# Key preparation of a four-layer cross-attention decoder: two square buffers, two key banks in turn, and the keys' low parts stored from GpSimd's queue

## The chip, the cores and the metric

One core of a Trainium2 chip runs the whole kernel. The metric is the time of one execution on the device in microseconds (us). Three executions of the kernel before took 3119.62, 3122.69 and 3124.01 us; the median is 3122.69 us. The smaller the better.

## The reference, cut to what matters

The model is a stack of four cross-attention and feed-forward layers. The stage that is changed prepares the keys and values of the first attention (L0) out of 6404 context rows of 128 numbers, and sums of the context that a later layer (L2) uses.

```python
def _L0_xattn_ref(q, k, v, Wq, bq, Wk, bk, Wv, bv, Wo, bo):   # k = v = ctx_1024, 6404 x 128
    qh = (q @ Wq + bq).reshape(B, Lq, H, D).transpose(0, 2, 1, 3)          # H = 16 heads of D = 8
    kh = (k @ Wk + bk).reshape(B, k.shape[1], H, D).transpose(0, 2, 1, 3)
    vh = (v @ Wv + bv).reshape(B, v.shape[1], H, D).transpose(0, 2, 1, 3)
    att = jnp.einsum('bhqd,bhkd->bhqk', qh, kh) * scale
    att = jax.nn.softmax(att, axis=-1)
    y = jnp.einsum('bhqk,bhkd->bhqd', att, vh)
...
x = x + jnp.tanh(g_xattn[0]) * _L0_xattn_ref(_layernorm(x, axis=-1), ctx_1024, ctx_1024, ...)
```

## The kernel before, in words

After constants and weights are set up, a preparation goes through the context in 17 tiles (`NTILE`) of 384 rows (`TC` = 3 chunks of 128, `TW` = 384). Then come sweeps over the keys for the attentions, which fill nearly all of the time. A tile m passes these stations, each an instruction or a few on one engine:

- SP loads the rows into one of four buffers `c_in` (`load_ctx`, L1572).
- TensorE (PE) turns them into PSUM bank 0 (`rows`, L2064); ScalarE (ACT) copies them to `c_T[m % 2]` (`rows`, L1896), here called the copy of tile m. GpSimd (POOL) stores that copy to `turned_context` (L1830).
- PE multiplies `c_T` by the key weights into PSUM bank 1 + m % 2 (L2079): K(m).
- ACT writes the high part of the keys, rounded to fp32r, to `kparts2[m % 2]` (L1885), and their squares to `ksq` (L1886). VectorE (DVE) writes the low part, which is the keys less the high part (L2328): low(m).
- SP stores both parts to `key_pieces`, each in two halves of 64 partitions (L1591): four transfers of 96 KB for a tile.
- PE sums the squares by head (`norms`, L2072), multiplies values (L2089) and adds to a Gram matrix (L2093); DVE adds the values' bias (L2321) and takes the largest norm (`longest`, L2333).

The order is written out by hand: each engine runs its own program, and the waits on semaphores join them. In PE's program one step is: K(m), turning tile m + 1, norms of tile m - 1, values of m, Gram of m. In DVE's: values of m, largest norm of m - 1, low(m). In ACT's: high part of m, squares of m, copy of m + 1. In SP's: two stores of the high part, a context load, two stores of the low part. Steps 1 to 12 run in hardware loops of four steps on PE, DVE and POOL, where addresses and counts are held in registers; 13 to 16 are written out (`TAIL`). SP loops over steps 1 to 8, and ACT has no loop.

Three of the waits matter here. PE begins K(m) only when low(m - 1) is done, though that low part was read from the other bank:

```python
if not first:
    pe.wait_ge(k_low, at(j, off, 1, 0))
te.matmul(PS[:, 1 + b, 0:TW], wk[:, 0, :], c_T[b], ...)
```

ACT writes the high part of m only when the four stores of tile m - 2 have landed (`buffer_out(act, k_out, ...)`), and when the norms of m - 1 have read the only square buffer. ACT copies tile m only when the values of m - 2 have been multiplied and the store of `c_T` of tile m - 2 has landed:

```python
act.wait_ge(v_ps, at(j, off, 1, -1))
buffer_out(act, ct_out, 16, j, off)
sc.activation(c_T[off % 2], PS[:, 0, 0:TW], ACT.Copy).then_inc(ct_ready, 1)
```

Of the kernel before, what the change touches and what calls it, by code (L numbers as in the profile page):

```python
# [122 lines left out]
def flamingo_decoder(nc, t, out, ks, v_scr, q_scr, m_scr, row_scr):  # L123

    with ExitStack() as ctx:
# [128 lines left out]
        gram_ps = sem("gram_ps")  # L254
        kn_ps = sem("kn_ps")
        kn_ev = sem("kn_ev")
        ct_out = [sem(f"ct_out{b}") for b in range(2)]
        later_k_out = [sem(f"later_k_out{b}") for b in range(2)]
        later_v_out = [sem(f"later_v_out{b}") for b in range(2)]
        v_in = sem("v_in")  # L260
# [1228 lines left out]
        USES = [(NTILE + 1) // 2, NTILE // 2]  # L1489
        STORES = 16 * PARTS * 2  # L1490
        KEYS_OUT = [STORES * u for u in USES]
        ROUNDS = (NTILE - 1) // UNROLL - 1
        TAIL = range(ROUNDS * UNROLL + 1, NTILE)

# [49 lines left out]
        def later_sp(sp, a, q):  # L1544
# [9 lines left out]
            if kind == "values":  # L1554
                sp.dma_start(v_scr[:, TC * j:TC * j + TC, a - 1, :], v_later[j % 2].rearrange("p c h v -> p c (h v)")).then_inc(later_v_out[j % 2], 16)
                if j + 2 < NTILE:
                    later_load(sp, j + 2)

        def buffer_out(eng, done, per, j, off):

            if j is not None:
                eng.wait_ge(done[off % 2], j * (UNROLL // 2 * per) + off // 2 * per)
            elif off >= 2:
                eng.wait_ge(done[off % 2], off // 2 * per)
# [3 lines left out]
        def _(sp):  # L1568
# [16 lines left out]
            def k_step(j, off, ahead=TC):  # L1585

                b = off % 2
                for c, done in enumerate((k_act, k_low)):
                    sp.wait_ge(done, at(j, off, 1, 1))
                    for e in range(2):  # L1590
                        sp.dma_start(key_scr[bass.ds(at(j, off, TC, 0), TC), 0, e, c].rearrange("c d t k -> (d t) c k"),  # L1591
                                     kparts2[b][HALF * e:HALF * e + HALF, c, :, 0, :].bitcast(F32)).then_inc(k_out[b], 16)
                    if ahead and c == 0:
                        sp.wait_ge(gram_mm, at(j, off, 1, 1))
                        load_ctx(j, off + UNROLL, ahead)

            k_step(None, 0)
            with sp.Fori(0, ROUNDS - 1) as j:
# [6 lines left out]
            for a in range(3):  # L1605
# [26 lines left out]

                first = SWEEPS[4 * a]
                for b in range(2):
                    sp.wait_ge(k_out[b], KEYS_OUT[b] + (STORES if a > 1 else 0))
                    if a:
                        sp.wait_ge(later_k_out[b], KEYS_OUT[b] * a)
                sp.wait_ge(rows_out, ROWS_OUT)
# [13 lines left out]
                with sp.If(need_max > 0):  # L1652
                    home = first.buf(0)
                    if a == 1:
                        for b in range(2):
                            sp.wait_ge(k_out[b], KEYS_OUT[b] + STORES)
                    sp.wait_ge(kr_in[home], KEYS_IN * (first.uses(0) + 1))
                    for hh in range(2):
                        q0 = 4 * hh * (NC + (NT if a == 1 else 0))
                        if hh:  # L1660
                            sp.wait_ge(mx_ps[a], q0)
                        load_keys(home, 0, hh, mx_in[a])
                        with sp.Fori(1, NC) as c:
                            sp.wait_ge(mx_ps[a], q0 + 4 * c)
                            load_keys(home, c, hh, mx_in[a])
                        for c in range(NC, NC + (NT if a == 1 else 0)):
                            sp.wait_ge(mx_ps[a], q0 + 4 * c)
                            load_keys(home, c, hh, mx_in[a])
# [14 lines left out]
                if a < 2:  # L1683
                    if a == 0:
                        sp.wait_ge(gram_mm, NTILE)
                        for b in range(2):
                            sp.wait_ge(ct_out[b], 16 * USES[b])
                    else:
                        sp.wait_ge(v_ev, NTILE + len(LATER_ITEMS))
                    for j in range(2):  # L1690
                        later_load(sp, j)
# [8 lines left out]
                for c in range(TC, first.n):  # L1700
                    sp.wait_ge(s_ready, first.groups + 4 * (c - TC) + 4)
                    if c == FULL:
                        for b in range(2):
                            sp.wait_ge(k_out[b], KEYS_OUT[b] + STORES)
                    load_keys(first.buf(c), c if c < FULL else c + 1, 0, kr_in[first.buf(c)])
                    if c - TC < 8:
                        load_left_keys((c - TC) // 4, (c - TC) // 2 % 2, (c - TC) % 2)
                    elif c - TC < 12:
                        load_left_strip((c - TC - 8) // 2, (c - TC) % 2)
                    elif c - TC < 12 + H:  # L1710
                        load_left_values(c - TC - 12)
                    later_stores(first, c)
                    if c == FULL - 1:
                        later_stores(first, None)
# [50 lines left out]
        def _(pool):  # L1765
# [61 lines left out]
            def k_step(j, off):  # L1827

                pool.wait_ge(ct_ready, at(j, off, 1, 1))
                g.dma_start(ct_scr[bass.ds(at(j, off, 1, 0), 1), :, :].rearrange("o p k -> p (o k)"), c_T[off % 2]).then_inc(ct_out[off % 2], 16)  # L1830

            k_step(None, 0)
            with pool.Fori(0, ROUNDS) as j:
# [32 lines left out]
        def _(act):  # L1866
# [10 lines left out]
            def k_step(j, off, first=False, last=False):  # L1877

                b = off % 2
                buffer_out(act, k_out, STORES, j, off)  # L1880
                act.wait_ge(k_ps, at(j, off, 1, 1))
                if not first:
                    act.wait_ge(kn_ps, at(j, off, 1, 0))
                keys = PS[:, 1 + b, 0:TW]
                sc.activation(kparts2[b][:, 0, :, 0, :], keys.rearrange("p (c k) -> p c k", c=TC), ACT.Identity, bias=bqk[:, 1, 0:1])  # L1885
                sc.activation(ksq[:, 0, :], keys, ACT.Square, bias=bqk[:, 1, 0:1]).then_inc(k_act, 1)  # L1886
                if not last:
                    rows(j, off + 1, first)

            def rows(j, off, first=False):  # L1890

                act.wait_ge(ct_ps, at(j, off, 1, 1))
                if not first:
                    act.wait_ge(v_ps, at(j, off, 1, -1))
                    buffer_out(act, ct_out, 16, j, off)
                sc.activation(c_T[off % 2], PS[:, 0, 0:TW], ACT.Copy).then_inc(ct_ready, 1)  # L1896

            rows(None, 0, True)
# [74 lines left out]
            for a in range(3):  # L1973
# [3 lines left out]
                if ATT[a] == "L1":  # L1977
                    for i in range(2):
                        act.wait_ge(k_ps, NTILE + i + 1)
                        if i == 0:  # L1980
                            for b in range(2):
                                act.wait_ge(k_out[b], KEYS_OUT[b])
                                act.wait_ge(later_k_out[b], KEYS_OUT[b])
                        sc.activation(xk_part(i, 0), PS[:, 4 + i, :], ACT.Copy)
                        sc.activation(ksq[:, :, :].rearrange("p a k -> p (a k)")[:, cols(i)], PS[:, 4 + i, :], ACT.Square).then_inc(k_act, 1)
                if a < 2:
                    for i in range(2):
                        act.wait_ge(q_ps, 2 * a + i + 1)
                        if a == 0 and i == 0:
                            act.wait_ge(ct_out[1], 16 * USES[1])  # L1990
                        sc.activation(q_parts[:, 0, cols(i)], PS[:, 2 + i, :], ACT.Identity, bias=bqk[:, 0, a:a + 1])
                        sc.activation(qsq[:, cols(i)], PS[:, 2 + i, :], ACT.Square, bias=bqk[:, 0, a:a + 1]).then_inc(q_act, 1)
                    for u in range(0, QU, 2):
# [57 lines left out]
        def _(pe):  # L2051
# [15 lines left out]
            def norms(j, off, first=False):  # L2067

                pe.wait_ge(k_act, at(j, off, 1, 1))
                if not first:  # L2070
                    pe.wait_ge(kn_ev, at(j, off, 1, 0))
                te.matmul(PS[0:32, 7, 0:TW], head_of[:, :], ksq[:, 0, :], start=True, stop=True).then_inc(kn_ps, 1)  # L2072

            def k_step(j, off, first=False, last=False, before_last=False):
                b = off % 2
                pe.wait_ge(ct_ready, at(j, off, 1, 1))
                if not first:
                    pe.wait_ge(k_low, at(j, off, 1, 0))
# [229 lines left out]
        def _(dve):  # L2308
# [9 lines left out]
            def k_step(j, off, first=False):  # L2318
# [3 lines left out]
                                b5[:, 0, :].rearrange("p (h d) -> p h d", h=H).unsqueeze(1).to_broadcast([P, TC, H, HD]), ALU.add).then_inc(v_ev, 1)  # L2322
                if not first:
                    longest(j, off - 1)
                buffer_out(dve, k_out, STORES, j, off)
                dve.wait_ge(k_act, at(j, off, 1, 1))
                keys = PS[:, 1 + b, 0:TW].rearrange("p (c k) -> p c k", c=TC)
                v.scalar_tensor_tensor(kparts2[b][:, 1, :, 0, :], keys, bqk[:, 1, 0:1], kparts2[b][:, 0, :, 0, :], ALU.add, ALU.subtract).then_inc(k_low, 1)  # L2328

# [27 lines left out]
            for a in range(3):  # L2357
# [19 lines left out]
                if ATT[a] == "L1":  # L2377
                    for i in range(2):
                        dve.wait_ge(k_act, NTILE + i + 1)
                        if i == 0:  # L2380
                            for b in range(2):
                                dve.wait_ge(k_out[b], KEYS_OUT[b])
# [90 lines left out]

                if a == 1:
                    for b in range(2):
                        dve.wait_ge(k_out[b], KEYS_OUT[b] + STORES)
# [41 lines left out]
```

## Time and profile before

| What | Value |
|---|---|
| median of three runs | 3122.69 us (3119.62 to 3124.01) |
| profiled execution, its own time | 3128.37 us |
| its span, first to last instruction | 3126.4 us |
| PE busy | 3009.3 us (96%) |
| ACT busy | 2522.6 us (81%) |
| DVE busy | 494.3 us (16%) |
| POOL busy | 205.8 us (7%) |

The profiled execution took 5.7 us more than the median of the runs, and 2.0 us of it lie outside the span. The page divides the span into 40 slices of 78 us; PE is busy nine tenths and more in nearly all of them. The preparation is the first slice and the beginning of the second: PE is at five tenths in the first, and the DMA engines, at six tenths, are busier there than anywhere else.

### The profile page before, as it was taken

Reading aid. Unit: us, or ns where it says so; the run is one execution under the profiler, and the core shown is the slowest. Engines: PE = TensorE matmul, PEld = TensorE weight load, DVE = VectorE, ACT = ScalarE, POOL = GpSimd, SP = SyncE. Lnnn points to the kernel's source line nnn. Section 1 sums busy time; section 2 is a strip of 40 time slices with the busy share of each in tenths; the row PEclk is TensorE's granted clock in tenths of the full one; section 3 lists DMA queues with packets and bytes.
Section 4 is the critical chain, followed back from the end, with each engine's and each line's share of the span. In section 5 each row is a group of like instructions: output and inputs, shape, how many; then the busy total and the mean of one; then the engine's idle time right before and its main releaser. Section 6 shows DMA issues by size and latency. Waiting matters only on the chain.

```text
span 3126.4 us, 54830 instructions
## 1 busy us (share of the span) xinstructions
PE 3009.3 (96%) x18636; PEld 1138.3 (36%) x18636; DVE 494.3 (16%) x1341; ACT 2522.6 (81%) x2892; POOL 205.8 (7%) x732
## 2 busy tenths in 40 slices
PE   5899999999989799999999999899899999999999
PEld 3333333323333523333333334666522222322256
DVE  2310010000122501100111013644300000100012
ACT  2699999999933299999999997322399999999963
POOL 3000000000000000000000001100000000000000
PEclk9899999999989999999999999999899999999999
DMA  6222121111240012112211124010011111111110
GB/s 161 65 63 74 47 68 52 37 37 57 62 105 0 14 53 64 60 58 73 66 37 39 53 66 124 21 46 1 3 37 37 37 37 46 54 38 36 37 39 8
DMA packets 166931, 157.25 MB, mean 50 GB/s; under 512 B 20776, under 2 KB 121628, under 8 KB 166748
## 3 DMA queue, kind: packets, MB, share of 16 engines
q1 hardware_dynamic: 159776, 149.27, 16.0%
q0 software_dynamic: 1088, 3.34, 0.3%
q8 instruction: 130, 2.13, 0.3%
q10 hardware_dynamic: 5884, 2.08, 0.3%
q14 instruction: 53, 0.43, 0.0%
HBM read 121.89 MB, written 32.91 MB: 50 GB/s over the span
## 4 chain that ended last, share of the span: by engine, by line
PE 92%; DVE 4%; issue 1%; SPq 1%; ACT 1%; POOL 1%; DMA 0%; ACTq 0%; DVEq 0%; POOLq 0%
PE PS L2243 40%; PE PS L2262 31%; PE PS L754 5%; PE PS L739 5%; PE PS L741 2%; PE PS L1050 2%; PE PS L1036 1%; PE PS L1513 1%; PE PS L1510 1%; SPq L1591 1%; PE PS L1037 0%; PE PS L1085 0%; PE PS L2223 0%; PE PS L2156 0%; PE PS L2229 0%
## 5 line engine op out<-in xcount | busy, mean ns | idle before, releaser
L2018 ACT ACTIVATE probs<-PS 128x1024 f32<-128x1024 f32 x2496 | 2283.2, 1234 | 41.7 <-PE PS L2262 36.7
L2243 PE MATMUL PS<-probs,vr 128*32 128x512 f32 (+1 forms) x9984 | 1327.4, 604 | 1.9 <-DVE accs L2488 1.9
L2262 PE MATMUL PS<-qs,kr 35*128 35x512 f32 (+2 forms) x4992 | 1067.2, 482 | 8.8 <-ACT probs L2018 3.4
L2262 PEld LDWEIGHTS PS<-qs,kr 35*128 35x128 f32 x4992 | 449.1, 184 | 1187.3 <-ACT probs L2018 819.1
L1849 POOL COPY vr<-vs 128x72 f32 (+1 forms) x624 | 157.8, 253 | 2694.6 <-PE PS L2243 2473.8
L777 ACT ACTIVATE probs<-PS 128x512 f32<-128x512 f32 x192 | 114.5, 598 | 272.0 <-PE PS L739 143.9
L2243 PEld LDWEIGHTS PS<-probs,vr 128*32 128x32 f32 x9984 | 197.3, 108 | 339.5 <-issue 272.2
L754 PEld LDWEIGHTS PS<-wide,probs 128*128 128x128 f32 x1280 | 151.5, 194 | 17.5 <-issue 16.7
L754 PE MATMUL PS<-wide,probs 128*128 128x128 f32 x1280 | 153.8, 277 | 0.5 <-DVE kf L812 0.5
L2488 DVE COPY accs<-PS 128x512 f32<-128x512 f32 x12 | 8.3, 692 | 782.8 <-PE PS L2229 782.8
L739 PE MATMUL PS<-xT,wide 128*128 128x512 f32 x224 | 106.7, 594 | 1.0 <-DVE probs L796 1.0
L997 ACT ACTIVATE probs<-PS,cols_w 128x512 f32<-128x512 f32 x48 | 32.8, 687 | 72.4 <-PE PS L1037 72.4
L1529 DVE TENSOR_SCALAR kparts<-PS,bqk 128x384 fp32r<-128x384 f32 x34 | 21.0, 618 | 362.3 <-PE PS L1510 362.3
L1538 DVE TENSOR_REDUCE kmax<-PS 32x1 f32<-32x384 f32 x34 | 18.8, 553 | 305.2 <-PE PS L1516 305.2
L812 DVE SCALAR_TENSOR_TENSOR kf<-PS,egate,kf 128x128 f32<-128x128 f32 x176 | 49.5, 344 | 106.7 <-PE PS L754 106.4
L1535 DVE TENSOR_TENSOR kf<-PS,b 128x384 f32<-128x384 f32 x34 | 19.0, 558 | 289.3 <-PE PS L1513 289.3
L739 PE MATMUL PS<-h_T,wide 128*128 128x512 f32 x128 | 60.2, 594 | 0.0
L796 DVE TENSOR_TENSOR probs<-probs,PS 128x512 f32<-128x512 f32 x64 | 44.0, 688 | 97.3 <-ACT probs L777 97.2
L1050 PE MATMUL PS<-probs,wide 128*128 128x512 f32 x96 | 54.7, 652 | 2.7 <-DVE probs L958 2.7
L739 PEld LDWEIGHTS PS<-xT,wide 128*128 128x128 f32 x224 | 39.5, 190 | 43.8 <-issue 30.4
L1036 PE MATMUL PS<-xT,wide 128*128 128x512 f32 x96 | 51.1, 615 | 2.0 <-ACT wide L990 2.0
L741 PE MATMUL PS<-xT,wide 128*128 128x512 f32 x96 | 49.0, 592 | 0.0
(313 smaller groups left out, 1203.2 us busy)
## 6 DMA issues: line engine op xcount, KB each, us to landing
kr<-key_pieces SPq DMA_DIRECT2D x1248, 64.0 KB
key_pieces<-kparts SPq DMA_DIRECT2D x172, 96.0 KB, 2.8
kr<-mask_strips SPq DMA_DIRECT2D x624, 4.0 KB
values<-kf SPq DMA_DIRECT2D x34, 216.0 KB, 4.1
vs<-values SPq DMA_DIRECT2D x2, 3672.0 KB, 16.9
c_T<-turned_context SPq DMA_DIRECT2D x18, 192.0 KB, 4.1
key_pieces<-probs SPq DMA_DIRECT2D x32, 96.0 KB, 3.2
c_in<-turned_context SPq DMA_DIRECT2D x16, 192.0 KB, 4.2
```

The lines of the kernel that those rows point to most:

```text
L739: last = te.matmul(PS[:, b, :], up_of(i, x_e, c), hT[:, cols(h)], start=True, stop=True)
L741: last = te.matmul(PS[:, 2 + b, :], swiglu_at(x_e, 1)[:, P * c:P * c + P], hT[:, cols(h)], start=True, stop=True)
L754: last = te.matmul(PS[:, bank, j * P:j * P + P], moe_hid[r % 2][:, 512 * c + P * j:512 * c + P * j + P], down_of(i, expert_of(i, h, e), c) ...
L777: nc.scalar.activation(moe_hid[r % 2][:, 512 * c:512 * c + 512], PS[:, bank_of(m, r, c), :], m.func).then_inc(h_act, 1)
L796: v.tensor_tensor(o, o, PS[:, 2 + bank_of(m, r, c), :], ALU.mult).then_inc(h_mul, 1)
L812: last = v.scalar_tensor_tensor(moe_acc[:, P * n:P * n + P], o, g, moe_acc[:, P * n:P * n + P], ALU.mult, ALU.add)
L1036: te.matmul(PS[:, u % 2, :], fw1[net][:, P * c:P * c + P], xT[:, cols], start=True, stop=True)
L1050: last = te.matmul(o, fw2[net][:, D * c:D * c + D], hid[u % 4], start=(c == 0), stop=False)
L1849: g.tensor_copy(dst, vs[:, bass.ds(c, 1), h0:h0 + H // 2, :].rearrange("p o h v -> p (o h) v")).then_inc(v_copied, 1)
L2018: sc.activation(prob[n % RING][:, :, q0:], PS[:, bank:bank + 2, q0:], ACT.Exp, scale=SCALE).then_inc(p_ready, 1)
L2243: last = te.matmul(PS[32 * j:32 * j + 32, 7, q0:], vr[s.buf(c)][:, at_v:at_v + 32], prob[(n + j // 2) % RING][:, j % 2, q0:], start=fresh, ...
L2262: last = te.matmul(o, kr[b][own, p, :], qs[own, T8 // 2 * s.hh + p, 512 * s.qh + q0:512 * s.qh + 512], start=True, stop=True)
```

## The change

PE waits before K(m) for low(m - 2) instead of low(m - 1). The squares get two buffers, `ksq[:, b, :]`, and ACT makes them from the high part in SBUF and not from PSUM, after the copy of the next tile and not before it; a semaphore `k_high` tells SP and DVE that the high part is there. The stores of the low part move from SP's queue to POOL's, behind the store of `c_T` of the same tile. They and that store count on one semaphore, `pool_out`, three transfers for a tile. ACT's copy of tile m, which waited for the store of `c_T` of tile m - 2, now waits for all three of that tile. SP's program for a step is: two stores of the high part, a context load. Later waits on the old counters are rewritten to the new ones.

```diff
+        HIGH_STORES = 16 * 2
+        POOL_STORES = 16 * 3
...
             def k_step(j, off, ahead=TC):
 
                 b = off % 2
-                for c, done in enumerate((k_act, k_low)):
-                    sp.wait_ge(done, at(j, off, 1, 1))
-                    for e in range(2):
-                        sp.dma_start(key_scr[bass.ds(at(j, off, TC, 0), TC), 0, e, c].rearrange("c d t k -> (d t) c k"),
-                                     kparts2[b][HALF * e:HALF * e + HALF, c, :, 0, :].bitcast(F32)).then_inc(k_out[b], 16)
-                    if ahead and c == 0:
-                        sp.wait_ge(gram_mm, at(j, off, 1, 1))
-                        load_ctx(j, off + UNROLL, ahead)
+                sp.wait_ge(k_high, at(j, off, 1, 1))
+                for e in range(2):
+                    store_keys(sp, j, off, e, 0).then_inc(k_out[b], 16)
+                if ahead:
+                    sp.wait_ge(gram_mm, at(j, off, 1, 1))
+                    load_ctx(j, off + UNROLL, ahead)
...
                 pool.wait_ge(ct_ready, at(j, off, 1, 1))
-                g.dma_start(ct_scr[bass.ds(at(j, off, 1, 0), 1), :, :].rearrange("o p k -> p (o k)"), c_T[off % 2]).then_inc(ct_out[off % 2], 16)
+                g.dma_start(ct_scr[bass.ds(at(j, off, 1, 0), 1), :, :].rearrange("o p k -> p (o k)"), c_T[off % 2]).then_inc(pool_out[off % 2], 16)
+                pool.wait_ge(k_low, at(j, off, 1, 1))
+                for e in range(2):
+                    store_keys(g, j, off, e, 1).then_inc(pool_out[off % 2], 16)
...
                 b = off % 2
-                buffer_out(act, k_out, STORES, j, off)
+                buffer_out(act, k_out, HIGH_STORES, j, off)
                 act.wait_ge(k_ps, at(j, off, 1, 1))
-                if not first:
-                    act.wait_ge(kn_ps, at(j, off, 1, 0))
                 keys = PS[:, 1 + b, 0:TW]
-                sc.activation(kparts2[b][:, 0, :, 0, :], keys.rearrange("p (c k) -> p c k", c=TC), ACT.Identity, bias=bqk[:, 1, 0:1])
-                sc.activation(ksq[:, 0, :], keys, ACT.Square, bias=bqk[:, 1, 0:1]).then_inc(k_act, 1)
+                sc.activation(kparts2[b][:, 0, :, 0, :], keys.rearrange("p (c k) -> p c k", c=TC), ACT.Identity, bias=bqk[:, 1, 0:1]).then_inc(k_high, 1)
                 if not last:
                     rows(j, off + 1, first)
+                if not first:
+                    act.wait_ge(kn_ps, at(j, off, 1, -1))
+                act.wait_ge(k_high, at(j, off, 1, 1))
+                sc.activation(ksq[:, b, :].rearrange("p (c k) -> p c k", c=TC), kparts2[b][:, 0, :, 0, :].bitcast(F32), ACT.Square).then_inc(k_act, 1)
...
                 if not first:
                     act.wait_ge(v_ps, at(j, off, 1, -1))
-                    buffer_out(act, ct_out, 16, j, off)
+                    buffer_out(act, pool_out, POOL_STORES, j, off)
                 sc.activation(c_T[off % 2], PS[:, 0, 0:TW], ACT.Copy).then_inc(ct_ready, 1)
...
-                te.matmul(PS[0:32, 7, 0:TW], head_of[:, :], ksq[:, 0, :], start=True, stop=True).then_inc(kn_ps, 1)
+                te.matmul(PS[0:32, 7, 0:TW], head_of[:, :], ksq[:, off % 2, :], start=True, stop=True).then_inc(kn_ps, 1)
...
                 if not first:
-                    pe.wait_ge(k_low, at(j, off, 1, 0))
+                    pe.wait_ge(k_low, at(j, off, 1, -1))
...
-                buffer_out(dve, k_out, STORES, j, off)
-                dve.wait_ge(k_act, at(j, off, 1, 1))
+                buffer_out(dve, pool_out, POOL_STORES, j, off)
+                dve.wait_ge(k_high, at(j, off, 1, 1))
```

The first place is ACT's program in steps 2 and 3. `kparts` and `probs` are the two homes of `kparts2`, `c_T` and `accs` the two of `c_T`; the names in brackets are the semaphores waited for. Before:

```order
L1885 ACTIVATE kparts<-PS,bqk 128x3x128 [waits kn_ps,k_ps,k_out0]
L1886 ACTIVATE ksq<-PS,bqk 128x384
L1896 ACTIVATE accs<-PS 128x384 [waits ct_out1,v_ps,ct_ps]
...
L1885 ACTIVATE probs<-PS,bqk 128x3x128 [waits kn_ps,k_ps,k_out1]
L1886 ACTIVATE ksq<-PS,bqk 128x384
```

With the change, the same two steps of ACT read:

```order
L1895 ACTIVATE kparts<-PS,bqk 128x3x128 [waits k_ps,k_out0]
L1909 ACTIVATE accs<-PS 128x384 [waits pool_out1,v_ps,ct_ps]
L1901 ACTIVATE ksq<-kparts 128x384 [waits k_high,kn_ps]
...
L1895 ACTIVATE probs<-PS,bqk 128x3x128 [waits k_ps,k_out1]
L1909 ACTIVATE c_T<-PS 128x384 [waits pool_out0,v_ps,ct_ps]
```

The squares moved behind the copy of the next tile, and the copy's wait is on `pool_out`, which also counts the stores of a low part.

The second place is POOL's program for the first steps (0, and 1 and 2 in the loop). Before:

```order
L1830 DMA turned_context<-c_T 128x384 [waits ct_ready]
...
L1830 ISA [waits ct_ready]
L1830 DMA turned_context<-accs 128x384
L1829 REGISTER_ALU
L1830 ISA [waits ct_ready]
```

With the change:

```order
L1839 DMA turned_context<-c_T 128x384 [waits ct_ready]
L1566 DMA key_pieces<-kparts 64x3x128 [waits k_low]
L1566 DMA key_pieces<-kparts 64x3x128
...
L1839 ISA [waits ct_ready]
L1839 DMA turned_context<-accs 128x384
L1566 ISA [waits k_low]
L1566 DMA key_pieces<-probs 64x3x128
L1566 ISA
L1566 DMA key_pieces<-probs 64x3x128
```

POOL's queue, which held one store for a tile, now holds three, with a second wait between them; the constants that POOL builds at the start stay ahead of the first.

## Rows read from the trace of the kernel before

**Rows 1.** Windows of the preparation: length, busy time by engine, clock, DMA share, GB/s

```profile
core 0: us, PE busy (x) PEld busy (x) DVE busy (x) ACT busy (x) POOL busy (x), PEclk, DMA share, GB/s
27.00:43.00 16.00, 9.27 (x44) 6.29 (x45) 5.18 (x12) 4.42 (x9) 2.32 (x5) 0.76 0.76 198
43.00:66.00 23.00, 16.18 (x101) 12.03 (x101) 7.98 (x16) 8.16 (x18) 2.71 (x5) 1.00 0.73 201
66.00:80.00 14.00, 9.32 (x57) 6.69 (x56) 6.06 (x14) 4.75 (x11) 2.17 (x4) 1.00 0.81 221
80.00:99.00 19.00, 13.62 (x70) 9.32 (x70) 13.35 (x53) 5.36 (x11) 1.63 (x3) 0.91 0.56 136
```

**Rows 2.** Timeline of PE, K(m) of steps 2, 5, 14, 15, 16 (start, us)

```profile
31.39 1.62 PE L2079 MATMUL PS<-c_T,wk 128*128 128x384 f32 x2 [12.92 <-DVE probs L2328]
46.56 0.91 PE L2079 MATMUL PS<-accs,wk 128*128 128x384 f32 x2 [2.22 <-DVE kparts L2328]
84.14 0.88 PE L2079 MATMUL PS<-c_T,wk 128*128 128x384 f32 x2 [1.12 <-DVE probs L2328]
89.32 1.56 PE L2079 MATMUL PS<-accs,wk 128*128 128x384 f32 x2 [2.17 <-DVE kparts L2328]
94.95 0.88 PE L2079 MATMUL PS<-c_T,wk 128*128 128x384 f32 x2 [1.05 <-DVE probs L2328]
```

**Rows 3.** Timeline of PE and DVE, step 11 and the head of step 12

```profile
71.64 0.88 PE L2079 MATMUL PS<-accs,wk 128*128 128x384 f32 x2 [1.17 <-DVE kparts L2328]
...
73.82 0.83 PE L2093 MATMUL PS<-accs 128*128 128x129 f32 x6
...
74.14 0.56 DVE L2321 TENSOR_TENSOR vs<-PS,b 128x384 f32 x1 [2.65 <-PE PS L2089]
74.62 0.53 DVE L2333 TENSOR_REDUCE kmax<-PS 32x384 f32 x1
75.08 0.60 DVE L2328 SCALAR_TENSOR_TENSOR probs<-PS,bqk,probs 128x384 fp32r<-128x384 f32 x1
...
75.83 0.88 PE L2079 MATMUL PS<-c_T,wk 128*128 128x384 f32 x2 [1.17 <-DVE probs L2328]
```

**Rows 4.** Waits between 27 and 99 us: who for whom, us, times, longest

```profile
PE PS L2079 <- DVE probs L2328: 21.0, 8, 12.9
ACT probs L1885 <- DMA key_pieces<-probs: 11.4, 4, 3.1
PE PS L2079 <- DVE kparts L2328: 10.1, 7, 2.2
ACT kparts L1885 <- DMA key_pieces<-kparts: 10.1, 3, 4.6
```

**Rows 5.** Timeline of ACT, PE, POOL: copies of tiles 0, 12, 13 and what follows them

```profile
9.97 0.49 ACT L1896 ACTIVATE c_T<-PS 128x384 f32<-128x384 f32 x1
...
10.61 1.62 PE L2079 MATMUL PS<-c_T,wk 128*128 128x384 f32 x2 [6.08 <-ACT c_T L1896]
...
26.41 0.74 POOL L1830 DMA_DIRECT2D turned_context<-c_T  x1
...
74.19 0.49 ACT L1896 ACTIVATE c_T<-PS 128x384 f32<-128x384 f32 x1
...
75.33 0.54 POOL L1830 DMA_DIRECT2D turned_context<-c_T  x1 [3.64 <-ACT c_T L1896]
...
78.37 0.49 ACT L1896 ACTIVATE accs<-PS 128x384 f32<-128x384 f32 x1
...
79.16 0.54 POOL L1830 DMA_DIRECT2D turned_context<-accs  x1 [3.29 <-ACT accs L1896]
```

**Rows 6.** SP's key stores: issue times, then landings issued in 27:43, 43:66, 66:80, 80:100

```profile
L1591 SPq DMA_DIRECT2D key_pieces<-kparts x36: 595/612/981, 13.5 to 99.3; - x36
L1591 SPq DMA_DIRECT2D key_pieces<-probs x32: 595/614/2101, 29.1 to 95.5; - x32
...
DMA to landing us min/median/max: 3.0/4.4/6.4
...
DMA to landing us min/median/max: 2.4/3.1/3.5
...
DMA to landing us min/median/max: 2.5/3.4/4.4
...
DMA to landing us min/median/max: 2.3/2.3/3.3
```

**Rows 7.** POOL's stores of the copy: issue time, then landings of 13:29 and 43:66

```profile
L1830 POOL DMA_DIRECT2D turned_context<-accs x8: 542/542/547, 27.2 to 87.5; - x8
...
DMA to landing us min/median/max: 2.5/3.6/4.8
...
DMA to landing us min/median/max: 2.9/3.2/3.8
```

**Rows 8.** Timeline of SP's queue: two stores in its loop, four outside

```profile
53.14 1.43 SPq L1591 DMA_DIRECT2D key_pieces<-probs  x2
...
82.68 2.74 SPq L1591 DMA_DIRECT2D key_pieces<-probs  x4
```

**Rows 9.** Timeline of DVE: low(2) and low(14)

```profile
36.40 0.59 DVE L2328 SCALAR_TENSOR_TENSOR kparts<-PS,bqk,kparts 128x384 fp32r<-128x384 f32 x1
...
88.58 0.60 DVE L2328 SCALAR_TENSOR_TENSOR kparts<-PS,bqk,kparts 128x384 fp32r<-128x384 f32 x1
```

More of the change, by code:

```diff
@@ L256, in flamingo_decoder @@
         kn_ev = sem("kn_ev")
-        ct_out = [sem(f"ct_out{b}") for b in range(2)]
+        pool_out = [sem(f"pool_out{b}") for b in range(2)]
+        k_high = sem("k_high")
         later_k_out = [sem(f"later_k_out{b}") for b in range(2)]
@@ L1491, in flamingo_decoder @@
         KEYS_OUT = [STORES * u for u in USES]
+        HIGH_STORES = 16 * 2
+        HIGH_OUT = [HIGH_STORES * u for u in USES]
+        POOL_STORES = 16 * 3
+        POOL_OUT = [POOL_STORES * u for u in USES]
         ROUNDS = (NTILE - 1) // UNROLL - 1
@@ L1557, in later_sp, with store_keys @@
                     later_load(sp, j + 2)
+        def store_keys(eng, j, off, e, c):
+            return eng.dma_start(key_scr[bass.ds(at(j, off, TC, 0), TC), 0, e, c].rearrange("c d t k -> (d t) c k"),
+                                 kparts2[off % 2][HALF * e:HALF * e + HALF, c, :, 0, :].bitcast(F32))
         def buffer_out(eng, done, per, j, off):
@@ L1634, in _ @@
                 for b in range(2):
-                    sp.wait_ge(k_out[b], KEYS_OUT[b] + (STORES if a > 1 else 0))
+                    sp.wait_ge(k_out[b], HIGH_OUT[b] + (STORES if a > 1 else 0))
+                    sp.wait_ge(pool_out[b], POOL_OUT[b])
                     if a:
@@ L1655, in _ @@
                         for b in range(2):
-                            sp.wait_ge(k_out[b], KEYS_OUT[b] + STORES)
+                            sp.wait_ge(k_out[b], HIGH_OUT[b] + STORES)
                     sp.wait_ge(kr_in[home], KEYS_IN * (first.uses(0) + 1))
@@ L1686, in _ @@
                         for b in range(2):
-                            sp.wait_ge(ct_out[b], 16 * USES[b])
+                            sp.wait_ge(pool_out[b], POOL_OUT[b])
                     else:
@@ L1703, in _ @@
                         for b in range(2):
-                            sp.wait_ge(k_out[b], KEYS_OUT[b] + STORES)
+                            sp.wait_ge(k_out[b], HIGH_OUT[b] + STORES)
                     load_keys(first.buf(c), c if c < FULL else c + 1, 0, kr_in[first.buf(c)])
@@ L1981, in _ @@
                             for b in range(2):
-                                act.wait_ge(k_out[b], KEYS_OUT[b])
+                                act.wait_ge(k_out[b], HIGH_OUT[b])
+                                act.wait_ge(pool_out[b], POOL_OUT[b])
                                 act.wait_ge(later_k_out[b], KEYS_OUT[b])
@@ L1989, in _ @@
                         if a == 0 and i == 0:
-                            act.wait_ge(ct_out[1], 16 * USES[1])
+                            act.wait_ge(pool_out[1], POOL_OUT[1])
                         sc.activation(q_parts[:, 0, cols(i)], PS[:, 2 + i, :], ACT.Identity, bias=bqk[:, 0, a:a + 1])
@@ L2381, in _ @@
                             for b in range(2):
-                                dve.wait_ge(k_out[b], KEYS_OUT[b])
+                                dve.wait_ge(k_out[b], HIGH_OUT[b])
+                                dve.wait_ge(pool_out[b], POOL_OUT[b])
                                 dve.wait_ge(later_k_out[b], KEYS_OUT[b])
@@ L2475, in _ @@
                     for b in range(2):
-                        dve.wait_ge(k_out[b], KEYS_OUT[b] + STORES)
+                        dve.wait_ge(k_out[b], HIGH_OUT[b] + STORES)
                 for s in SWEEPS[4 * a:4 * a + 4]:
```

## The prediction

> **What bounds the kernel now.** Everything that the change touches lies in the preparation, before the sweeps; the sweeps keep their instructions, so their time cancels. I read the views in this order: windows of the preparation, to see whether one resource is full; PE's timeline, for the pace; one step of PE and DVE, for what sets it; the waits, for what else is held up; last the issue and landing times of the stores, because the change moves those.
>
> The windows show that nothing is full [rows 1]: between 27 and 99 us PE is busy 48.4 of 72 us, ACT 22.7, POOL 8.8, and the DMA engines are at 0.56 to 0.81. So the stage is bound by a chain of waits. K(m) is the mark to count by: K(2) starts at 31.39 and K(16) at 94.95 [rows 2], 63.56 us for 14 steps. One step shows the ring [rows 3]: K(11) starts at 71.64, PE works to 74.65 (3.01 us), DVE adds the values, takes the norm and ends low(11) at 75.68, which is 4.04 us after K(11) began, and 0.15 later K(12) starts, released by that low part. A step takes 4.19 us, 1.17 of them PE's idle time. All fifteen starts of K in this stretch are waits for a low part [rows 4]. ACT waits 21.5 us in seven places for stores of keys to land [rows 4], beside that ring.
>
> **The change part by part.** The sum is made against the profiled execution, 3128.4 us, which is 5.7 above the median of the runs; the median gets the same difference.
>
> *K(m) no longer waits for low(m - 1).* This breaks the 4.19 ring. If nothing else bound, a step would go down to PE's own 3.01 us, 1.18 less, some 17 us over 14 steps. What is late next decides.
>
> *The copy of tile m now waits for the low stores of tile m - 2.* This wait is new, and it lies ahead of K(m). It closes a ring over two steps: low(m - 2) ends; POOL issues two stores one after the other; the second lands; ACT copies tile m; K(m); low(m). Its terms:
>
> 1. K(m) to the end of low(m): 4.04 [rows 3]. It doesn't get shorter, because low(m) still stands behind the values of m and a norm on DVE, and these behind PE's order.
> 2. End of low(m - 2) to POOL's first issue. POOL's store of `c_T` starts 0.65 after the copy's end in the loop (74.68 to 75.33) and 0.30 in the part written out (78.86 to 79.16) [rows 5]. Of the seven even tiles 2 to 14 only the last is outside the loop: 0.65.
> 3. Issue of one low store on POOL, not in the trace. The nearest row on the same queue is the store of `c_T`, 128 rows of 1536 bytes, 0.54 [rows 7]; the nearest of the same shape is SP's, median 0.61 [rows 6]. In proportion to the pieces (64 x 3 = 192 against 128) POOL's would be 0.81. I take 0.70, between these; 0.54 is the low end, and the high end is SP's slowest issue, 2.10 [rows 6].
> 4. Between the two issues 0.20, as on SP in its loop (1.43 for two of 0.61), 0.1 outside (2.74 for four) [rows 8].
> 5. Landing of the second store from its issue. POOL's stores of 192 KB land like SP's of 96 KB in the same stretch: 3.2 against 3.1 [rows 7, 6]. I take SP's medians by stretch: 4.4, 3.1, 3.1, 3.4, 3.4, 2.3, 2.3 for the stores of tiles 2, 4, ... 14 [rows 6], together 22.0. The lower bound is the fastest, 2.3; the upper 6.4.
> 6. The copy, 0.49, and 0.15 until K starts [rows 5].
>
> Without landing that is 4.04 + 0.65 + 0.70 + 0.20 + 0.64 = 6.23. From K(2) to K(16) there are seven such pairs of steps: 43.6 + 22.0, less 0.45 for the last one outside the loop, 65.15. Step 2 ran at the low clock (K took 1.62, not 0.88) and needed 5.60 to the end of low(2), 1.56 more than 4.04 [rows 2, 9]; step 14 had DVE's layer norm in front and needed 5.04, 1.00 more [rows 2, 9]. Both stay: 67.7.
>
> *The start.* POOL builds constants until 26.41 and then issues the store of `c_T` of tile 0, 0.74 [rows 5]; the two low stores of tile 0, ready long before, follow at 27.2 and 27.95. POOL's first stores land after 3.6 [rows 7], at 31.55, and K(2) begins 0.64 later, at 32.2 and not at 31.39. K(16) then starts at 32.2 + 67.7 = 99.9, against 94.95: 4.95 us later.
>
> *The clock.* With 4.7 us a step and 3.01 us of work PE idles 1.7 us and more; unevenly, since the even and the odd chain needn't be half a period apart. After an idle of 2.17 us the granted clock was at the low level in step 15 (K took 1.56), after 2.22 us in step 5 it was not (0.91) [rows 2]. I add one such step, 1.56.
>
> *What costs or gives nothing.* The squares later, from SBUF, into two buffers: norms of m - 1 start about 1.1 us after K(m), and the squares, right behind the copy, are done 0.6 after it; if that cover failed, PE would stall there by what is missing. ACT's wait for landings before the high part goes, as SP's two high stores start a whole step earlier; those waits lay beside the ring. SP's queue loses two of four stores a step; it was near the pace itself (two pairs of 1.43 and a load), and with it gone nothing else waits for SP, context loads being four tiles ahead. On POOL the three issues with their waits take 0.54 + 1.40 + 1.5, about 3.4 us of a 4.7 us step; the store of `c_T` of the next tile queues behind the low stores, and only the low stores end the wait. ACT's weight loads stand behind the squares; in front of the high part they have some 2 us before low(m) needs it. Behind the preparation the first sweep's key loads wait for the last low store, with some 10 us before the first scores need them. Steps 15, 16 and what follows K(16) I leave as they are.
>
> The sum: 4.95 + 1.56 = 6.5 us longer. 3128.4 + 6.5 = 3134.9 for an execution like the profiled one, **3129.2** for the median.
>
> **A rule against the rows.** The landing is the largest unknown. SP's 96 KB stores landed in 3.1 to 4.4 us while the DMA engines were at 0.73 to 0.81, and in 2.3 at 0.56 [rows 6, 1]. The Trainium skill, DMA: Bandwidth & Descriptors, in the section Anatomy of one DMA, fits a transfer from GpSimd's queue with 2.0 us and the bytes over 436 GB/s: 2.2 us for 96 KB. With it the eight landings would give back 8.0 us, and the estimate by that page would be 3121.2. The quiet end of the stage agrees with that rule, the busy part does not; it is weighed as the first rival, out of rows.
>
> **The rivals.** (a) *The low stores land as in the quiet stretch*, in 2.3 us, and the issue is 0.54, because the stores now leave by two queues. A pair of steps is then 8.37, K(2) starts at 30.9 (landing 2.5, the fastest of POOL's first two), and K(16) at 30.9 + 58.6 - 0.45 + 2.56 = 91.6: 3.3 us earlier, **3119.4**, faster than before. It decides at a landing of about 2.7, where a pair costs what two steps cost today with their hitches. For it: 2.3 at 80 to 100 us. Against: the same bytes move in the same stretch, and the median was 3 or more until 80 us. If step 15's low clock goes too, it is about 6 us. (b) *POOL's queue becomes the bound*: with 2.10 for an issue a pair grows by 2.8, eight times, 22.4 us: **3151.6**; with 1.1 it is 3135.6. For it: pieces of 512 bytes on a queue that so far saw long rows. Against: POOL's issues were all 0.54 to 0.74. (c) *The clock falls in every pair*, six more steps at 1.56: **3138.6**. For it: 2.17 us of idle was enough once. Against: 2.22 once was not.
>
> **How the numbers follow.** The forecast gets 0.50, with an own range of 3125 to 3133 from 0.54 to 0.81 for the issue and 0.3 us on the landings; (a) 0.20, (b) 0.15, (c) 0.15. A measurement of this kernel can tell 0.2%, 6.2 us, from no change: below 3116.4 is faster, above 3128.9 slower. Half of (a) may fall under the lower line, for its saved clock step: faster 0.10. The forecast stands at the upper line: 0.22 of it below, 0.28 above; with half of (a) and 0.04 of (b) and (c) that is 0.36 for the same, and 0.54 for slower. The range goes from 3118, just under (a), to 3143, above (c) and the milder half of (b).
>
> **What would show it.** Right: ACT's copies wait for stores of key pieces by POOL, K waits for ACT's copy and no longer for DVE, POOL's issues take about 0.7, K(16) starts near 100 us, at a pace of 4.7 us, and the sweeps are as long as before. Wrong: K at 3 to 4 us a step with PE's idle gone; or POOL busy without a gap, which is (b); or K of 1.5 us and more in many steps, which is (c).

## The result, and the profile after

The kernel got slower. In nine executions each, side by side, the changed kernel took 3135.2 us in the median (3129.7 to 3141.6) and the kernel before 3123.7 us (3119.6 to 3128.7). The ratio is 1.0037, with a 95% interval of 1.0029 to 1.0046: 11.5 us more, where 6.5 had been forecast. The profiled execution took 3134.2 us, with a span of 3132.6.

The stage is read by the same mark as before, the start of K(m). These rows are PE's timeline of the changed kernel: K of the even steps 2 to 16, and of the odd step 13 (start, us, idle time of PE before it, and its releaser).

```profile
32.76 1.65 PE L2093 MATMUL PS<-c_T,wk 128*128 128x384 f32 x2 [15.35 <-ACT c_T L1909]
43.83 1.17 PE L2093 MATMUL PS<-c_T,wk 128*128 128x384 f32 x2 [3.03 <-ACT c_T L1909]
54.30 1.39 PE L2093 MATMUL PS<-c_T,wk 128*128 128x384 f32 x2 [3.08 <-ACT c_T L1909]
65.22 1.65 PE L2093 MATMUL PS<-c_T,wk 128*128 128x384 f32 x2 [3.54 <-ACT c_T L1909]
75.73 0.91 PE L2093 MATMUL PS<-c_T,wk 128*128 128x384 f32 x2 [1.66 <-ACT c_T L1909]
86.42 1.65 PE L2093 MATMUL PS<-c_T,wk 128*128 128x384 f32 x2 [3.81 <-ACT c_T L1909]
91.81 0.98 PE L2093 MATMUL PS<-accs,wk 128*128 128x384 f32 x2
96.93 0.91 PE L2093 MATMUL PS<-c_T,wk 128*128 128x384 f32 x2 [2.01 <-ACT c_T L1909]
106.10 1.65 PE L2093 MATMUL PS<-c_T,wk 128*128 128x384 f32 x2 [3.12 <-ACT c_T L1909]
```

K(16) starts at 106.10 and not at 94.95 [rows 2], 11.15 us later, close to the 11.5 us of the whole time. The releaser is now ACT's copy in every even step, where it was DVE's low part [rows 2, 4]. The odd steps hardly wait: step 13 starts as soon as PE is through with step 12. So, from K(4) on, PE does two steps in a row and then stands for 1.7 to 3.8 us.

One pair of steps shows the new ring; the rows are from the timelines of DVE, POOL and ACT of the changed kernel, between K(12) at 86.42 and K(14) at 96.93.

```profile
91.82 0.60 DVE L2342 SCALAR_TENSOR_TENSOR kparts<-PS,bqk,kparts 128x384 fp32r<-128x384 f32 x1
...
93.09 1.27 POOL L1566 DMA_DIRECT2D key_pieces<-kparts  x2 [5.47 <-DVE kparts L2342]
...
96.39 0.49 ACT L1909 ACTIVATE c_T<-PS 128x384 f32<-128x384 f32 x1 [2.92 <-DMA key_pieces<-kparts]
```

Low(12) ends at 92.42, POOL issues two stores from 93.09 to 94.36, they land, the copy of tile 14 starts at 96.39 and K(14) 0.54 later. K(12) to the end of low(12) takes 6.00 and the rest 4.51, 10.51 us for two steps.

The waits between 27 and 112 us of the changed kernel (who for whom, us, times, longest):

```profile
PE PS L2093 <- ACT c_T L1909: 35.6, 8, 15.3
ACT c_T L1909 <- DMA key_pieces<-kparts: 29.7, 8, 4.7
```

Eight copies, those of the even tiles, wait 29.7 us for stores of low parts. ACT's waits of 21.5 us ahead of the high part [rows 4] and PE's for the low part are gone from the list.

Issue times and landings of the low stores on POOL, 27 to 112 us:

```profile
L1566 POOL DMA_DIRECT2D key_pieces<-kparts x17: 641/643/649, 27.0 to 111.6; - x17
...
DMA to landing us min/median/max: 2.2/2.9/4.7
```

An issue takes 0.64 us, and two stand back to back. The landings are in the range of SP's of the kernel before, whose medians were 2.3 to 4.4 by stretch [rows 6].

The same windows as [rows 1], of the changed kernel:

```profile
core 0: us, PE busy (x) PEld busy (x) DVE busy (x) ACT busy (x) POOL busy (x), PEclk, DMA share, GB/s
27.00:43.00 16.00, 8.04 (x36) 5.82 (x36) 5.18 (x12) 3.43 (x7) 6.12 (x11) 0.67 0.69 194
43.00:66.00 23.00, 15.54 (x73) 11.08 (x74) 6.14 (x12) 6.72 (x14) 8.38 (x15) 0.83 0.69 181
66.00:80.00 14.00, 11.55 (x56) 8.34 (x55) 4.61 (x9) 4.44 (x9) 4.15 (x7) 0.80 0.56 138
80.00:99.00 19.00, 13.17 (x65) 9.56 (x64) 8.53 (x34) 4.91 (x10) 7.42 (x12) 0.82 0.63 163
```

The column to look at is PEclk, the granted clock as a share of the full one: from 43 to 80 us it was 1.00 before and is 0.80 to 0.83 now. Up to 80 us the DMA engines have less to do in the same time.

The two profiled spans lie only 6.2 us apart, less than K(16) and the runs say. The difference is behind the stage. The sweeps began at 117.0 us in the profiled execution of the kernel before and at 128.7 in that of the changed kernel, 11.7 us later, and from there to the end of the span it was 3009.4 and 3003.9 us. The former ran its first 20 us at a granted clock of 0.50, the latter 4 us at 1.00 and then 4 us at 0.57. Why the clock differs there no run shows. The medians of the runs are what counts here.

### The profile page after: what moved, and what is told of

The parts are those of the page before. It is cut to its first block, busy times and chain, and to the rows that moved or that the text cites. A ratio compares the mean times of both kernels' runs of the same rounds, so it can differ in the third digit from the quotient of the medians.

```text
span 3132.6 us, 54869 instructions
## 1 busy us (share of the span) xinstructions
PE 3014.0 (96%) x18636; PEld 1145.3 (37%) x18636; DVE 494.2 (16%) x1341; ACT 2522.2 (81%) x2892; POOL 227.7 (7%) x766
## 4 chain that ended last, share of the span: by engine, by line
PE 92%; DVE 4%; issue 1%; DMA 1%; ACT 1%; POOL 1%; POOLq 0%; SPq 0%; DVEq 0%; ACTq 0%
PE PS L2257 39%; PE PS L2276 31%; PE PS L755 5%; PE PS L740 5%; PE PS L1051 2%; PE PS L742 2%; PE PS L1037 1%; PE PS L1518 1%; PE PS L1515 1%; DMA key_pieces<-kparts 1%; PE PS L1038 0%; PE PS L1086 0%; PE PS L2237 0%; PE PS L2170 0%; PE PS L2243 0%
## 5 line engine op out<-in xcount | busy, mean ns | idle before, releaser
L2032 ACT ACTIVATE probs<-PS 128x1024 f32<-128x1024 f32 x2496 | 2282.6, 1243 | 32.2 <-PE PS L2276 27.0
L740 PE MATMUL PS<-xT,wide 128*128 128x512 f32 x224 | 106.7, 594 | 1.0 <-DVE probs L797 1.0
L1037 PE MATMUL PS<-xT,wide 128*128 128x512 f32 x96 | 52.0, 625 | 2.0 <-ACT wide L991 2.0
L2093 PE MATMUL PS<-c_T,wk 128*128 128x384 f32 x18 | 12.6, 795 | 41.7 <-ACT c_T L1909 41.7
```

Of the source, the lines that this page charges most:

```text
L740: last = te.matmul(PS[:, b, :], up_of(i, x_e, c), hT[:, cols(h)], start=True, stop=True)
L1037: te.matmul(PS[:, u % 2, :], fw1[net][:, P * c:P * c + P], xT[:, cols], start=True, stop=True)
L2032: sc.activation(prob[n % RING][:, :, q0:], PS[:, bank:bank + 2, q0:], ACT.Exp, scale=SCALE).then_inc(p_ready, 1)
```

## The experiments

The kernel before took 3123.7, 3129.9 and 3123.4 us in the three sets of runs, so only the ratio to the kernel before of the same set is compared, and an expected time is held against the ratio times 3123.7 us. Beside it stands K(16) of the one profiled execution.

| Kernel | Ratio, 95% interval | K(16) starts at |
|---|---|---|
| before | 1 | 94.95 |
| changed | 1.0037 (1.0029 to 1.0046) | 106.10 |
| e1, copy free of the low stores | 0.9967 (0.9953 to 0.9982) | 83.28 |
| e2, banks only | 0.9984 (0.9972 to 0.9996) | 88.86 |
| e3, stores only | 1.0037 (1.0024 to 1.0050) | 103.36 |
| e4, filler | 1.0017 (1.0005 to 1.0028) | 102.02 |
| e5, e1 with the low stores on SP | 0.9970 (0.9961 to 0.9979) | 85.20 |
| e6, squares first | 1.0023 (1.0014 to 1.0032) | 106.19 |
| e7, e1 with squares first | 0.9972 (0.9961 to 0.9983) | 85.32 |
| e8, e1 with the copy's store first | 0.9960 (0.9947 to 0.9972) | 82.84 |

The theory was that the copy's wait for the low stores is the loss; the rivals were the stores on POOL's queue in themselves, and the other parts of the change.

### e1: the copy waits only for its own store

```diff
+        ct_out = [sem(f"ct_out{b}") for b in range(2)]
-        POOL_STORES = 16 * 3
+        POOL_STORES = 16 * 2
...
-                g.dma_start(ct_scr[bass.ds(at(j, off, 1, 0), 1), :, :].rearrange("o p k -> p (o k)"), c_T[off % 2]).then_inc(pool_out[off % 2], 16)
+                g.dma_start(ct_scr[bass.ds(at(j, off, 1, 0), 1), :, :].rearrange("o p k -> p (o k)"), c_T[off % 2]).then_inc(ct_out[off % 2], 16)
...
-                    buffer_out(act, pool_out, POOL_STORES, j, off)
+                    buffer_out(act, ct_out, 16, j, off)
```

> The changed kernel, but the copy of a tile waits only for the store of the copy two tiles back; the low stores count on a semaphore of their own, which only the next writer of their buffer and the later readers wait for. Theory (the loss is the copy's wait for the landing of the low stores, with PE's low clock in its wake): the waits of ACT's copy for key pieces are gone, K follows at 3.3 to 4 us a step, held by PE's own 3.0 us and POOL's three issues, K(16) starts at 80 to 90 us and not 106, and the kernel takes 3108 to 3118 us, faster than both. Rival (the low stores on POOL's queue are what costs, by their issue and their landing, whoever waits): K stays at 4.5 us a step or more, 3128 us or more.

Measured: 0.9967, which is 3113.4 us, and K(16) at 83.28. These are K(4), K(10) and K(16) of e1 from PE's timeline, and three of its waits between 27 and 112 us.

```profile
39.59 0.91 PE L2094 MATMUL PS<-c_T,wk 128*128 128x384 f32 x2 [1.85 <-ACT c_T L1910]
...
61.46 0.91 PE L2094 MATMUL PS<-c_T,wk 128*128 128x384 f32 x2 [1.18 <-ACT c_T L1910]
...
83.28 0.81 PE L2094 MATMUL PS<-c_T,wk 128*128 128x384 f32 x2
```

```profile
PE PS L2094 <- ACT c_T L1910: 15.6, 5, 11.8
...
ACT c_T L1910 <- DMA turned_context<-c_T: 7.1, 6, 1.9
ACT kparts L1896 <- DMA key_pieces<-kparts: 6.3, 3, 2.5
```

K follows at 3.84 us a step (53.76 us for 14), K takes 0.8 to 0.9 from step 3 on, and the copy's wait for low stores is gone; the 7.1 us that are left for the copies of even tiles are for `c_T`'s own store. All the stores and all the engines' work are those of the changed kernel, and 0.7% of the time, some 22 us, lies between them. The rival that the stores cost on POOL whoever waits is out.

### e2: the kernel before, with only PE's wait moved to the low part two tiles back

```diff
-                    pe.wait_ge(k_low, at(j, off, 1, 0))
+                    pe.wait_ge(k_low, at(j, off, 1, -1))
```

> The kernel before with one line changed: PE waits before K for the low part two tiles back. Theory: the ring through the low part was one of two bounds of about the same length; SP's queue with four stores and a load takes some 4.1 us a step in its loop, and ACT's high part waits for all four to land, so little is won: 3118 to 3123 us, K(16) at 90 to 95 us. Rival (the ring through the low part was the only bound, and the rest of the change spoils the gain): 3108 to 3114 us.

Measured: 0.9984, 5 us faster in the kernel before's time, and K(16) at 88.86, a little earlier than expected. The looser wait is a gain, not a cost, but only about half of that of e1. K waits for ACT's copy here, 19.9 us in six places, and ACT's high part for stores of keys, 25.7 us in nine. That these waits are the next bound fits the theory but isn't shown: e5 below has 28.3 us of them and a lower ratio.

### e3: the kernel before, with only the low stores moved to POOL and counted with the copy's store

```diff
-                for c, done in enumerate((k_act, k_low)):
...
+                sp.wait_ge(k_act, at(j, off, 1, 1))
+                for e in range(2):
+                    store_keys(sp, j, off, e, 0).then_inc(k_out[b], 16)
...
+                pool.wait_ge(k_low, at(j, off, 1, 1))
+                for e in range(2):
+                    store_keys(g, j, off, e, 1).then_inc(pool_out[off % 2], 16)
...
-                    buffer_out(act, ct_out, 16, j, off)
+                    buffer_out(act, pool_out, POOL_STORES, j, off)
```

> The kernel before with only the low stores moved to POOL's queue, counted together with the store of the copy; one square buffer, squares before the copy, and PE's wait for the low part of the tile before as they were. Theory: the new wait is the loss and needs neither the second square buffer nor the looser wait on PE; ACT's copies wait for key pieces, a pair of steps takes 9.5 to 10.5 us, 3129 to 3137 us. Rival (the squares from SBUF behind the copy, or the looser order of PE, cost the time): 3121 to 3126 us, as before.

Measured: 1.0037, the same as the whole change, though K(16) is 2.7 us earlier in the profile. K(2) and K(16) of e3:

```profile
32.85 1.65 PE L2091 MATMUL PS<-c_T,wk 128*128 128x384 f32 x2 [14.38 <-ACT c_T L1907]
...
103.36 0.88 PE L2091 MATMUL PS<-c_T,wk 128*128 128x384 f32 x2 [0.42 <-DVE probs L2340]
```

70.5 us for seven pairs, 10.07 a pair. The loss needs neither the second square buffer nor the looser order on PE. ACT's copies wait 18.4 us in 13 places for stores of low parts. K(16) waits for DVE again: in this kernel both rings are there, and now one ends last, now the other.

### e4: filler on PE in the idle time

Eight matmuls behind the Gram matmuls of each odd step, with results that nothing uses, are added to the changed kernel.

```diff
                 ins.then_inc(gram_mm, 1)
+                if off % 2:
+                    for _ in range(8):
+                        te.matmul(PS[:, 3, 0:D], wk[:, 0, :], wv5[:, 0, :], start=True, stop=True)
```

> The changed kernel with eight matmuls of weights by weights into an unused PSUM bank behind the Gram matmuls of every odd step, 2.5 us at the full clock, which nobody reads. Theory: they fill PE's idle time of 3 to 4 us before the even steps, the granted clock stays high, K of even steps takes 0.8 to 0.9 us again, K(16) starts some 6 us earlier, 3127 to 3132 us. Rival (the low clock lies beside the wait and costs nothing): 3134 us or more, with the filler's time on top where it is late.

Measured: 1.0017 where the change has 1.0037, and K(16) 4.1 us earlier. K(4), K(8), K(12), K(16) of e4:

```profile
45.82 0.91 PE L2093 MATMUL PS<-c_T,wk 128*128 128x384 f32 x2 [3.58 <-ACT c_T L1909]
...
64.95 0.91 PE L2093 MATMUL PS<-c_T,wk 128*128 128x384 f32 x2 [1.08 <-ACT c_T L1909]
...
84.40 0.91 PE L2093 MATMUL PS<-c_T,wk 128*128 128x384 f32 x2 [1.79 <-ACT c_T L1909]
...
102.02 0.91 PE L2093 MATMUL PS<-c_T,wk 128*128 128x384 f32 x2 [1.28 <-ACT c_T L1909]
```

All even K after K(2) take 0.91, as at the full clock, and the granted clock is up. These are the last three of the windows above, in the same columns, for e4:

```profile
43.00:66.00 23.00, 18.16 (x109) 14.43 (x109) 6.13 (x12) 6.74 (x14) 8.34 (x14) 0.93 0.65 182
66.00:80.00 14.00, 11.81 (x80) 9.17 (x79) 4.60 (x9) 4.94 (x10) 5.08 (x9) 1.00 0.64 167
80.00:99.00 19.00, 16.39 (x114) 13.22 (x113) 12.31 (x46) 5.84 (x12) 7.77 (x14) 1.00 0.62 161
```

More work on PE makes the kernel faster by 0.2%, some 6 us. So about half of the loss, by the ratios, is the low clock that follows the wait, and the rest the wait itself. K(16) alone would say a third (4.1 of 11.15 us), but it mixes two things. Over the seven pairs, K(m) to the end of low(m) took 31.2 us in e4 and 37.5 in the change, 6.3 less; the landings of the second stores, up to the copy's start, took 25.65 and 23.23 us, 2.4 more; the one of the first pair alone took 5.4. The waits of e4's copies add up to 29.7 us in eight as in the change, so that sum doesn't show the gain.

### e5: e1 with the low stores back on SP's queue

```diff
-                pool.wait_ge(k_low, at(j, off, 1, 1))
-                for e in range(2):
-                    store_keys(g, j, off, e, 1).then_inc(pool_out[off % 2], 16)
...
+                sp.wait_ge(k_low, at(j, off, 1, 1))
+                for e in range(2):
+                    store_keys(sp, j, off, e, 1).then_inc(pool_out[b], 16)
```

> The kernel with the free copy (low stores on their own count), and the low stores back on SP's queue behind the context load: the two square buffers, the two banks and the squares behind the copy without the move to POOL. Theory: without the wait on the copy the next bound is SP's queue with four stores and a load, 4.1 us a step in its loop, so the move to POOL is worth about 6 us once its wait is gone: K(16) at 88 to 94 us, ratio to the kernel before 0.997 to 0.9995. Rival (POOL's queue is worse for the stores in any case): as fast as the free copy or faster, 0.9967 or less.

Measured: 0.9970 against e1's 0.9967, and K(16) at 85.20, earlier than the theory had it. The high stores of three steps in SP's queue of e5:

```profile
49.27 1.41 SPq L1567 DMA_DIRECT2D key_pieces<-probs  x2
...
53.23 1.39 SPq L1567 DMA_DIRECT2D key_pieces<-kparts  x2
...
57.12 1.39 SPq L1567 DMA_DIRECT2D key_pieces<-probs  x2
```

SP's pace in the loop is 3.9 us a step, a little under the 4.1 expected; over the whole stage K follows at 3.98 in e5 and at 3.84 in e1, 1.9 us at K(16). So the 6 us that the theory gave to the move to POOL are not there, and the intervals of the ratios show no gain of the move at all. By the middle values, what e5 wins over e2 comes from the rest of the change (own counts for high and low stores, two square buffers, the squares later); the runs don't separate these further.

### e6 and e7: the squares ahead of the copy again

In e6 the changed kernel, in e7 the kernel e1 makes the squares before the copy of the next tile.

```diff
-                if not last:
-                    rows(j, off + 1, first)
                 if not first:
                     act.wait_ge(kn_ps, at(j, off, 1, -1))
...
+                if not last:
+                    rows(j, off + 1, first)
```

> The changed kernel with the squares (from SBUF, two buffers) again ahead of the copy of the next tile. Theory: the copy waits for the low stores anyway, so 0.5 us of work ahead of it is free, and the norms on PE come earlier: ratio to the kernel before 1.002 to 1.005, as with the change. Rival (the squares behind the copy hold up the norms and with them PE): 2 us or more faster than the change, 1.002 or less.

> The kernel with the free copy, and the squares ahead of the copy of the next tile. Theory: now the copy is on the chain from K to the next K, so 0.5 us ahead of it shows in some of the steps: K(16) at 84 to 90 us, ratio to the kernel before 0.9970 to 0.9990. Rival (PE's order or POOL's queue bound alone): 0.9967 as with the squares behind.

e6 has K(16) at 106.19, as the change. But its ratio of 1.0023 lies 4.4 us under the change's, the intervals hardly overlap, and its profiled execution (3137.58 us) was 7.9 us slower than its median. So it isn't shown that the place of the squares is free where the copy waits for the stores; the rival, which had 2 us or more for it, stays open. e7 has 0.9972 and K(16) at 85.32, 2 us later than e1; its interval holds e1's ratio, so whether the squares' place is worth something without the wait stays open too.

### e8: POOL's queue in the order in which its stores get ready

To e1 is added that POOL stores the copy of tile m + 1 before it waits for low(m).

```diff
-            def k_step(j, off):
+            def store_copy(j, off):
...
+            def k_step(j, off, last=False):
+
+                if not last:
+                    store_copy(j, off + 1)
                 pool.wait_ge(k_low, at(j, off, 1, 1))
                 for e in range(2):
                     store_keys(g, j, off, e, 1).then_inc(pool_out[off % 2], 16)
```

> The kernel with the free copy, and POOL's queue in the order in which its stores get ready: the store of the copy of tile m + 1 ahead of the low stores of tile m. Theory: ACT's copies waited 7 us for stores of copies that stood behind POOL's wait for a low part; that wait goes, K(16) at 78 to 83 us, ratio to the kernel before 0.9950 to 0.9967. Rival (the low stores, now later, hold up DVE, or the DMA engines at 0.83 are the bound): 0.9965 to 0.9985.

Measured: 0.9960, the lowest of all, with K(16) at 82.84. ACT's waits for `c_T`'s own store, 7.1 us in e1, are down to 0.7. The interval overlaps e1's, so e8 is clearly faster than the kernel before and the change, and faster than e1 only by its middle value.

## Why the prediction was right, and which term was too small

**What stands.** The direction and the mechanism: the copy's new wait closes a ring over two steps, K waits for the copy and no longer for DVE, and 3135.2 lies in the range of 3118 to 3143. e1 shows that this wait is the whole loss and more, e3 that the move to POOL with the shared count is enough to make it. Two of the signs named for a right forecast did not come: K(16) near 100 us and a pace of 4.7 us a step; they were 106.1 and 5.24.

**The terms from the end of low(m - 2) to K(m).** Forecast for seven pairs: 0.65, 0.70, 0.20, 22.0 of landings and 0.64 a pair, less 0.45, 36.9 us. Measured, from the seven ends of low(m) to the next even K: 35.8. The issue was 0.64, the second one followed without the 0.20, POOL's start after the low part was 0.67 (92.42 to 93.09), and the copy and K's start took 0.54. The sum was right, with some luck: the landings, from the second issue to the copy's start, came to 23.2 where 22.0 had been forecast, and the rest to 12.6 where it had been 14.9. Nor did the landings follow the stretches: 3.2, 3.1, 3.4, 2.7, 4.8, 2.7 and 3.4 pair by pair.

**The term that was too small: K(m) to the end of low(m), with the clock.** Forecast: 4.04 a pair, 1.56 for the low clock in step 2 and once more, 1.00 for the layer norm, 32.4 in all. Measured: 6.00, 5.51, 5.63, 6.00, 4.07, 6.00, 4.30 for the steps 2 to 14, together 37.5. Five of the seven ran with K of 1.17 to 1.65. These are the seven windows from K(m) to the end of low(m) in the changed kernel, in the columns of the windows above:

```profile
32.76:38.76 6.00, 6.00 (x23) 4.31 (x23) 1.53 (x3) 1.73 (x4) 0.70 (x2) 0.60 0.56 146
43.83:49.34 5.51, 5.51 (x24) 3.85 (x24) 1.53 (x3) 1.84 (x4) 0.59 (x1) 0.69 0.63 177
54.30:59.93 5.63, 5.63 (x24) 3.81 (x24) 1.53 (x3) 2.00 (x5) 0.59 (x1) 0.70 0.60 164
65.22:71.22 6.00, 6.00 (x19) 4.35 (x20) 1.53 (x3) 1.84 (x4) 0.59 (x1) 0.50 0.41 117
75.73:79.80 4.07, 3.28 (x19) 2.43 (x20) 1.54 (x3) 1.72 (x4) 1.86 (x3) 1.00 0.79 185
86.42:92.42 6.00, 6.00 (x20) 4.47 (x21) 1.54 (x4) 1.73 (x4) 0.59 (x1) 0.52 0.37 100
96.93:101.23 4.30, 4.30 (x24) 2.98 (x24) 3.86 (x19) 2.12 (x5) 1.11 (x2) 1.00 0.60 145
```

The five long ones had a granted clock of 0.50 to 0.70, the two others 1.00. Against 4.04 a pair, the low clock cost 9.0 us in the steps 2 to 12, where 3.12 had been forecast; the layer norm cost 0.3 and not 1.00. The prediction counted one more low-clock step and gave "the clock falls in every pair" a chance of 0.15; it fell in four pairs beyond step 2, and in K(16). The reason stood in the text and wasn't followed through: the even and the odd steps needn't be half a period apart. K(m + 1) waits only for its own copy, and the stores which that waits for had landed by then, so the odd step follows at once and PE's whole slack of a pair, 1.7 to 3.8 us, lies in one piece before the even K. The prediction priced it as 1.7 us a step. Whether the clock would have held if the slack had been divided evenly no run shows.

**The sum.** K(2) came at 32.76 against 32.2. K(16) at 106.10 against 101.5 (99.9 and one clock step): 0.6 from the start, 5.1 from the term with the clock, 1.1 back from the rest of the ring. K(16) itself was slow too: low(16) ended 5.24 us after it, against 3.59 before.

**What was put at nothing.** SP's relief: e5 has all four stores on SP and is as fast as e1 within the intervals, so that its queue was "near the pace itself" didn't count. The squares behind the copy: open, as e6 may be some 4 us faster than the change. ACT's lost waits were not tested by themselves.

**The rivals.** (a), landings of 2.3 us throughout, did not come: the median was 2.9 us. (b) did not either: POOL's issue took 0.64 and its queue had gaps. (c) was half true, on top of the forecast, and is what made 6.5 us into 11.5: it had 9.4 us more than the forecast, and 5.0 came. Its sign, K of 1.5 us and more, showed in three even steps beyond step 2 (8, 12 and 16).

**The rule.** The Trainium skill, DMA: Bandwidth & Descriptors, in the section Anatomy of one DMA, fits a transfer from GpSimd's queue with 2.0 us and the bytes over 436 GB/s, an estimate of 2.2 us for 96 KB. The fastest low store on POOL landed in 2.2 us and the median in 2.9, so here that estimate is the lower end, and the measured median decides.

## What to carry to other kernels

A semaphore that counts transfers of different stations makes the earliest user wait for the latest of them: here it put a store that depends on the end of a step in front of the beginning of the step after next, and one counter more turned a loss of 0.37% into a gain of 0.33%. When a wait is made looser, draw the next ring out to its end, in steps, with the time from issue to landing in it, before counting a gain. And if the slack of two steps can collect in one place, price the clock with the whole of it there; here that term was the one that was too small.

## What the runs showed of the hardware that I had not expected

More work on PE made a kernel faster: eight matmuls in the idle time of every odd step took about 6 us off the change, with all even K after K(2) at 0.91, where five of seven had taken 1.17 to 1.65 us. In the changed kernel each of the five even K after 3.03 to 3.81 us of idle time took 1.17 us or more, and the two after 1.66 and 2.01 took 0.91. But the idle time just before it doesn't tell it alone. K(4) of e4 stood behind 3.58 us of idle time and took 0.91, after the filler. The next rows are K(11) of e3, which has no filler, and K(12) of e6.

```profile
80.25 0.91 PE L2091 MATMUL PS<-accs,wk 128*128 128x384 f32 x2 [3.02 <-ACT accs L1907]
...
84.96 1.24 PE L2093 MATMUL PS<-c_T,wk 128*128 128x384 f32 x2 [1.86 <-ACT c_T L1909]
```

The granted clock from K(11) on, 80.25 to 84.30 us of e3, was 1.00 after 3.02 us of idle time; from K(12) on, 84.96 to 90.50 us of e6, it was 0.69 after 1.86.

Two stores of 64 x 3 pieces of 512 bytes went through POOL's queue in 0.64 us each, little more than one of 128 rows of 1536 bytes (0.54 [rows 7]), and landed about as fast as through SP's queue (median 2.9 us here, 2.3 to 4.4 by stretch there [rows 6]). Which queue issues the low stores made no difference to the kernel's time that these runs show (e1 and e5).
